# Six-layer linear attention on eight cores: the feed-up's third quarter ahead of the output projection, and another order at both ends

### What is the reference?

```python
def layer(out, l):                       # out: tokens x 128
    q, k, v = out @ Wq[l] + bq[l], out @ Wk[l] + bk[l], out @ Wv[l] + bv[l]
    Qp, Kp = favor_phi(q, omega[l]), favor_phi(k, omega[l])   # exp(+-u - |x|^2/2)
    a = causal_linear_attention(Qp, Kp, v)                    # numerator / denominator
    h1 = layer_norm(out + a @ Wo[l] + bo[l], g1[l], be1[l])
    y = relu(h1 @ W1[l] + bf1[l]) @ W2[l] + bf2[l]
    return layer_norm(h1 + y, g2[l], be2[l])

xn = layernorm(x)
result = x + six_layers(xn) + (int8_matmul(xn, weight_q) * scales + bias)
```

### What was edited?

In every step the third quarter of the feed-up, `hidden(b, 2)`, is issued before `project_out(a)` instead of after it, and the ring of banks gives `h2` its place ahead of `wo`. In the first steps the constant table is loaded before the first layer's value bias. GpSimd adds the first input residual, which needs the `bo` load, one step later and behind the work for the second block's norm. VectorE stores the first values ahead of the first exponent biases, and builds the omegas of layers 1 to 5 after the first keys are stored. The exponent biases of layers 1 to 5 are made in one go at the end of step 0 instead of in two parts (1 to 3, then 4 and 5). In the closing step PE multiplies by the states before it transposes `z1` and attends after the second half of the feed-down, and VectorE masks the scores before it normalises `z1`.

```diff
@@ ring of banks
-  ("x0", g.pre), ("warm_x0", warm_start), ("wo", g.a), ("h2", g.b), ("h3", ...
+  ("x0", g.pre), ("warm_x0", warm_start), ("wo", g.a if g.closing else None), ("h2", g.b), ("wo", g.a if not g.closing else None), ("h3", ...
@@ loads
+            sp.dma_start(cst[:, C_CAUSAL:C_ALL], const[:, C_CAUSAL:C_ALL]).then_inc(s["table_loaded"], 16)
             sp.dma_start(r[:, 0, R_BV, :], rows[0, :, 0:P].to_broadcast([P, P])).then_inc(s["bv_loaded"], 16)
-            sp.dma_start(cst[:, C_CAUSAL:C_ALL], const[:, C_CAUSAL:C_ALL]).then_inc(s["table_loaded"], 16)
@@ tensor, in a step
+                if g.closing:
+                    attend_states(g.a)
                 if g.b is not None:
                     transpose_z("z1", g.b, z1, "z1_ready", "z1_transposed")
...
-                if g.closing:
-                    attend_states(g.a)
-                    attend(g.a)
                 if g.c is not None:
                     feed_down(g.c, 1)
+                if g.closing:
+                    attend(g.a)
...
-                if g.f == 0:
-                    exp_biases(range(1, 4), X[:, 2, 0:P], "bias_rest_summed")
                 if g.b is not None:
                     hidden(g.b, 1)
+                    hidden(g.b, 2)
                 if g.a is not None and not g.closing:
                     project_out(g.a)
-                if g.b is not None:
-                    hidden(g.b, 2)
...
                 if g.i == 0:
-                    exp_biases(range(4, L), X[:, 2, P:2 * P], "bias_last_summed")
+                    exp_biases(range(1, L), X[:, 2, :], "bias_rest_summed")
@@ vector, in a step
+                if g.closing:
+                    mask_scores(g.a)
                 if g.i == 1:
-                    exp_biases(range(4, L), X[:, 2, P:2 * P], "bias_last_summed")
+                    exp_biases(range(1, L), X[:, 2, :], "bias_rest_summed")
                 if g.f == 0:
+                    store_values(g.f)
                     exp_biases(range(0, 1), B, "bias_summed")
-                    omegas(range(1, L))
...
                     normalise(z1, t1, 1, "z1_ready")
-                if g.closing:
-                    mask_scores(g.a)
...
-                if g.f is not None:
+                if g.f is not None and g.f > 0:
                     store_values(g.f)
...
                 if g.f == 0:
-                    exp_biases(range(1, 4), X[:, 2, 0:P], "bias_rest_summed")
+                    omegas(range(1, L))
@@ gpsimd
+            def input_residual(b):
+                ck.wait("z0_ready", b, 1, 1)
+                if b == 0:
+                    pool.wait_ge(s["bo_loaded"], 16)
+                g_.tensor_tensor(by_chunk(x_tok[:, b, :]), by_chunk(z0[:, b, :]), bo0[:, :].unsqueeze(1).to_broadcast(chunks),
+                                 ALU.add).then_inc(s["x0_tok"], 1)
...
-                if g.pre is not None:
-                    ck.wait("z0_ready", g.pre, 1, 1)
-                    if g.pre == 0:
-                        pool.wait_ge(s["bo_loaded"], 16)
-                    g_.tensor_tensor(by_chunk(x_tok[:, g.pre, :]), by_chunk(z0[:, g.pre, :]), bo0[:, :].unsqueeze(1).to_broadcast(chunks),
-                                     ALU.add).then_inc(s["x0_tok"], 1)
+                if g.pre == 1:
+                    input_residual(0)
+                if g.pre is not None and g.pre > 0:
+                    input_residual(g.pre)
```

More of the change, by code:

```diff
@@ L194, in build @@
         names = """bv_loaded ident_loaded table_loaded vec_loaded bo_loaded quant_loaded warm_set powers_set q_rows_summed rows_summed om_ready b_sq_ready b_lin_ready
-            coef_ready bias_summed bias_rest_summed bias_last_summed e_bias_ready e_masked_ready warmed vbd_set keep_set
+            coef_ready bias_summed bias_rest_summed e_bias_ready e_masked_ready warmed vbd_set keep_set
             stats0 mv0 vep0 rstd0 z0_ready z0_transposed x0_dim x0_tok
@@ L268, in build @@
             for what, u in (("warm_start", warm_start), ("ff", g.c), ("h3", g.c if g.c != U - 1 else None), ("v", g.f), ("warm_ff", warm_ff), ("qk", g.f),
-                            ("h0", g.b), ("l0", g.f), ("l1", g.f), ("x0", g.pre), ("warm_x0", warm_start), ("wo", g.a), ("h2", g.b), ("h3", g.b if g.b == U - 1 else None),
+                            ("h0", g.b), ("l0", g.f), ("l1", g.f), ("x0", g.pre), ("warm_x0", warm_start), ("wo", g.a if g.closing else None), ("h2", g.b), ("wo", g.a if not g.closing else None), ("h3", g.b if g.b == U - 1 else None),
                             ("warm_hidden", warm_hidden)):
@@ L527, in transpose_z @@
                 if what == "z1" and u == 0:
-                    pe.wait_ge(s["e_bias_ready"], 3)
-                    pe.wait_ge(s["e_masked_ready"], 12)
+                    pe.wait_ge(s["e_bias_ready"], 2)
+                    pe.wait_ge(s["e_masked_ready"], 8)
                 if what == "z1":
@@ L692, in key_features @@
                     if f == NB:
-                        act.wait_ge(s["e_bias_ready"], 3)
-                        act.wait_ge(s["e_masked_ready"], 12)
+                        act.wait_ge(s["e_bias_ready"], 2)
+                        act.wait_ge(s["e_masked_ready"], 8)
                 act.activation(feat[:, f % 2, 1, g, :], bank_of[("l0", "l1")[g], f][:, T:2 * T], ACT.Exp,
```

### What did one profiled run look like?

How to read it: one execution, slowest core, us unless ns; L and a number is a source line. 1 busy time by engine, 2 the same in 40 slices (tenths; PEclk the granted TensorE clock), 3 DMA queues, 4 the chain that set the end, 5 groups by cost and what they waited for, 6 DMA issues and landing times.

```text
span 327.3 us, 16744 instructions; the slowest of 8 cores (321.9 to 327.3 us)
## 1 busy us (share of the span) xinstructions
PE 300.4 (92%) x7006; PEld 251.7 (77%) x7006; DVE 241.4 (74%) x760; ACT 224.0 (68%) x546; POOL 224.1 (68%) x383
## 2 busy tenths in 40 slices
PE   7698799999999999999999999999999999999673
PEld 4486687887887887887887887887877878877563
DVE  3458789669799569789669789668678667666685
ACT  3456677687687687687687687687687687687331
POOL 5367638778687677687687696687696587675442
PEclk9769999999999999999999999999999999999998
DMA  5502211011111010110100110100110100000001
GB/s 107 190 18 33 33 41 31 18 27 22 28 46 24 26 29 16 32 46 19 31 28 18 32 46 17 34 26 19 30 41 22 34 6 2 4 2 4 18 3 49
DMA packets 11898, 10.25 MB, mean 31 GB/s; under 512 B 1328, under 2 KB 11568, under 8 KB 11824
## 3 DMA queue, kind: packets, MB, share of 16 engines
q1 hardware_dynamic: 11824, 9.19, 11.8%
HBM read 8.66 MB, written 0.52 MB: 28 GB/s over the span
## 4 chain that ended last, share of the span: by engine, by line
PE 58%; DVE 24%; POOL 7%; issue 6%; DMA 3%; SPq 1%; ACT 0%; DVEq 0%; POOLq 0%
PE G L561 11%; PE X L469 7%; PE G L390 5%; PE G L423 4%; PE G L521 4%; PE B L485 4%; DVE z L792 4%; PE G L426 3%; PE B L497 3%; PE G L394 3%; PE G L391 3%; PE B L509 3%; DVE pw L801 3%; PE G L441 3%; DVE a_tok L832 3%
## 5 line engine op out<-in xcount | busy, mean ns | idle before, releaser
L707 ACT ACTIVATE qm<-G,e_masked 128x256 f32<-128x256 f32 x192 | 76.5, 514 | 0.0
L713 ACT ACTIVATE relu<-G,vec 128x256 f32<-128x256 f32 x72 | 36.3, 505 | 40.1 <-PE G L394 40.1
L1069 POOL TENSOR_TENSOR vep<-mv,powers 128x2 f32<-128x2 f32 x52 | 10.1, 195 | 65.5 <-DVE mv L787 65.0
L561 PE MATMUL G<-w,relu 128*128 128x128 f32 x384 | 52.8, 281 | 0.2 <-issue 0.2
L561 PEld LDWEIGHTS G<-w,relu 128*128 128x128 f32 x384 | 46.6, 191 | 4.6 <-issue 4.6
L695 ACT ACTIVATE feat<-G,e_bias 128x256 f32<-128x256 f32 x48 | 20.1, 472 | 37.0 <-PE G L426 37.0
L1108 POOL COPY vbd<-vtok 32x256 f32<-32x256 f32 x96 | 40.4, 420 | 7.3 <-DVE vtok L866 2.9
L792 DVE TENSOR_SCALAR z<-t,mv,rstd 128x128 f32<-128x128 f32 x88 | 36.1, 453 | 4.8 <-POOL rstd L1071 3.0
L1071 POOL TENSOR_TENSOR rstd<-vep,powers 128x2 f32<-128x2 f32 x52 | 36.4, 700 | 4.1
L423 PE MATMUL G<-lin,coef 64*128 64x256 f32 x192 | 31.8, 407 | 0.8 <-ACT lin L670 0.3
L469 PE MATMUL X<-qm,feat 64*32 64x128 f32 x1536 | 32.3, 278 | 0.0
(11 more groups left out here) (118 smaller groups left out, 791.4 us busy)
## 6 DMA issues: line engine op xcount, KB each, us to landing
r<-in_rows SPq DMA_DIRECT2D x20, 112.0 KB, 3.0
w<-in_weights SPq DMA_DIRECT2D x15, 115.0 KB, 2.1
w<-in_weights SPq DMA_DIRECT2D x10, 115.5 KB, 2.1
w<-in_weights SPq DMA_DIRECT2D x10, 96.0 KB, 2.2
w<-in_weights SPq DMA_DIRECT2D x1, 576.0 KB, 9.8
xin<-in_x SPq DMA_DIRECT2D x4, 128.0 KB, 7.1
result<-x_tok SPq DMA_DIRECT2D x4, 128.0 KB, 1.9
r<-in_rows SPq DMA_DIRECT2D x1, 384.0 KB, 8.9
```

The source lines that it names most:

```text
L561: last = mm(to[:, n * P:(n + 1) * P], relu[:, k, n * P:(n + 1) * P], weights(c, W_2 + k * P), start=(k == 0 and n == 0), stop=(k == FB - 1 ...
L707: act.activation(qm[:, g, e, :], bank_of[("l0", "l1")[g], f][:, 0:T], ACT.Exp, bias=e_masked[:, e, f // NB, g:g + 1]).then_inc(s["q_masked ...
L713: act.activation(relu[:, k, :], bank_of[("h0", "h1", "h2", "h3")[k], b][:, 0:T], ACT.Relu, bias=vec[:, b // NB, V_BF1 + k:V_BF1 + k + 1]). ...
```

### How fast was the old version?

| | before |
|---|---|
| median of 3 runs | 329.53 us (328.64 to 329.59) |
| profiled execution, its own time | 329.08 us |
| span of its slowest core (core 3) | 327.3 us |
| spans of the 8 cores | 321.9 to 327.3 us |
| mean granted TensorE clock, core 3 / core 4 | 0.982 / 0.999 |
| span of core 4 | 321.9 us |
| busy share of PE / DVE / ACT / POOL on core 3 | 92% / 74% / 68% / 68% |

### What was expected?

The prediction took TensorE to bound the steps. About 9 us from the steps, 1.5 from the first steps and 0.5 from the closing step sum to 11 us, giving 318.5 us, between 314 and 325.

### Faster or slower?

Run time went down by 2.9%.

| | before | after |
|---|---|---|
| median, us | 329.56 (4 runs; lowest 328.64) | 319.52 (4 runs, 319.33 to 319.86) |
| ratio of the times, 95% interval | | 0.9711 [0.9683, 0.9739] |
| span of the slowest core in the profile, us | 327.3 (core 3) | 317.5 (core 4) |
| spans of the 8 cores, us | 321.9 to 327.3 | 316.6 to 317.5 |

A forecast was written before the change was run, and what follows sets the result against it.

The forecast's parts named there:

- The steps: Between 40 and 290 us: third feed-up quarter fills TensorE's wait for a_dim, 0.43 us earlier a step, about 9 us in 21.
- The first steps: Start of the kernel: without GpSimd's bo wait and the biases of layers 1 to 3 ahead, 1.5 us gained.
- the storing of the first keys: Start of the kernel: keys stored about 1.2 us earlier, first keys-by-values product able to start some 1.9 us earlier.
- the clock: Early on, the slowest core's low granted clock may end sooner, which would add to the gain; no size given.
- What is given back up to the second product: Step 0: the larger batch of biases gives back about 0.4 us of the gain at the start.
- The closing step: End of the kernel: states' product fills TensorE's 0.93 us wait for z1, but masking first delays z1; 0.5 us gained.
- The slower case: In 21 steps: third quarter's ReLU or first norm 0.6 us late, 12.6 us lost, about 331 us; chance of slower 0.06.

### Why the prediction held, and which of its terms were mis-sized

**Main cause.** The largest part of the gain is that the third feed-up quarter fills the time in which TensorE waited for `a_dim`, the attention result from VectorE that the output projection reads. With this swap alone the kernel took 324.83 us (ratio 0.9873 [0.9843, 0.9903]), and a step of the last layer 12.00 us instead of 12.30. Next come the first input residual, moved so that GpSimd no longer waits for the `bo` load ahead of the second block's norm (alone 0.9937 [0.9915, 0.9959]) and the closing step's new order (alone 0.9962 [0.9937, 0.9987]); the other changes of the first steps alone came to 0.9975 [0.9947, 1.0003], which can't be told from nothing. The four add up to 2.5%, beside the 2.9% of the whole change, within their intervals. The Trainium skill's page "PSUM — Partial Sum Buffer", section "Engine vs sequencer instructions", says that matmuls start and complete in program order and that GpSimd's queue is a strict FIFO. The traces agree: a ready product stood for 0.36 us behind one that waited, and GpSimd, whose input for the second norm was ready at 11.4 us, took its power at 13.80, behind the residual that waited until 12.61.

**The steps: right in mechanism, too large in size.** The prediction took 0.43 us for each of 21 steps, about 9 us, although the waits that it meant to fill came to 6.9 us in all. From the second to the last keys-by-values product the changed kernel gains 5.15 us in 22 steps. Three things are in the difference.

- The prediction had the keys-by-values product start 0.57 us behind the start of the output projection, held by the copy of the keys. It starts 0.64 us behind it, and with that copy cut to half (0.38 us instead of 0.65) it still does. So it is not the copy: the quarter that left had taken 0.53 us there, but the distance from the projection to its next neighbour grew from 0.47 to 0.64 us. What is saved is 0.36 us.
- The stretch from the keys to `attend` became about 0.05 us longer, and so 0.30 us a step are left.
- In the four steps in which VectorE rounds the quantised input it gains nothing (-0.11 to +0.03 us). In three of them the first feed-up quarter waits 0.35 to 0.36 us for a sum on VectorE, and with the rounding cut to one column such a step fell from 12.41 to 12.01 us. In the first of the four the cut changed nothing (12.60 us either way), and its cause is open. The prediction had counted the gain in these steps as well, from the waits of TensorE alone.

**The first steps: too small, and by another way.** The prediction counted 1.5 us: TensorE freed of the biases of layers 1 to 3, and GpSimd of the wait for `bo`. Between the slowest cores it is 3.5 us: the first keys-by-values product starts at 14.70 instead of 18.57 us, and 0.37 us are given back up to the second. The mis-sized term is the storing of the first keys: the prediction had it 1.2 us earlier, and it ended at 14.65 instead of 17.86 us, 3.2 us earlier. The wait for `bo` was the larger part: with only the residual moved the first product started at 14.28 to 15.50 us on all cores. With biases, table and omegas moved but the residual left in place it still started as late as 17.05 us; that is 1.5 us earlier than before, but by the second product nothing was left of it (29.76 us, before 29.64). Part of the time is the clock. On the slowest core before, TensorE was granted half the clock (0.50, the level of 1.2 GHz) from about 12 to 22 us, after it had been busy for 0.80 of the 2 us before 10 us, for want of the constant table. So on this core the fall of the clock cannot be put on `bo`. On the others the runs point to it: the clock fell ahead of 24 us on 17 of 32 cores in the four kernels that wait for `bo` there, and on 1 of 32 in the four that don't. The Trainium skill's page "TensorE: Matmul & The Clock Gate", section "What's actually happening", says that "the default state is throttled, and activity releases the throttle"; the trace of the slowest core agrees, with the clock back at 1.00 from 21.9 us, after TensorE had been busy without a break from 16 us on. The prediction named the clock as something that might add to the gain, but put no number to it. What is given back up to the second product is more than the 0.4 us that it allowed: on a core at the full clock, first to second product took 9.85 us before, 10.86 with biases, table and omegas moved alone, 10.60 with the residual moved alone, and 11.44 on the slowest core after.

**The closing step: 1.1 us instead of 0.5, by luck.** The prediction meant to fill a wait for `z1` of 0.93 us with the states' product. That step failed: TensorE still waits there, 0.98 us for the states in its place, and later 1.06 us for `a_dim` before the closing projection. What went is a pause of 1.71 us inside the closing `attend`, which the trace of before shows and which the prediction left out. It stood on six of the eight cores before, the slowest among them. On the two cores without it the old order took 22.84 and 22.85 us from the last keys-by-values product to the end, and with the new closing order alone that takes 23.44 to 23.66 us on every core. Without the pause the new order would have been a loss.

**The slower case did not come.** The prediction feared that the bank of the values, which now waits for the third quarter's ReLU, or the first norm would be late. Between 40 and 282 us the changed kernel's TensorE has two kinds of waits, 1.2 us for the normalised inputs of the transposes and 1.1 us for the feed-down's sum, and none for that ReLU.

**The sum.** 9 + 1.5 + 0.5 = 11 us was predicted, and 5.15 + 3.5 + 1.1, some 9.8 us, is what the slowest cores show. That the total is close is luck: one term that was too large met two that were too small. Against the core that kept the full clock before (321.9 us), the slowest core after (317.5 us) is only 4.4 us shorter. That core started its first product as early as the changed kernel does (14.63 and 14.70 us), so the gain in the first steps is there only on cores that drew a late load or a low clock.

### What carries over to other kernels?

In an engine that issues in a fixed order, work that is ready belongs ahead of work that waits; its gain is not the length of the piece moved (0.53 us here) but what the distance between its two old neighbours shrinks by (1.00 to 0.64 us), and it can vanish in steps in which another engine is full, so such steps are counted by themselves. A wait for a late load is put behind all that doesn't need that load, above all in the first microseconds, where the idle time it spreads cost TensorE its clock on many cores. A gain at the end of a program is compared on every core, since a pause that only some of them draw can pass for it. When every step's opening instruction is listed for all cores, stretches of the program can be compared without the cores that drew a bad start.

### What did the hardware show that was not expected?

In the kernel before, TensorE paused 1.45 to 1.87 us inside the closing `attend` on six of the eight cores, each time behind the 58th of 64 records; on cores 1 and 2 the 64 ran through. Over the four kernels with the old closing order it paused there for 1.44 to 2.15 us on 25 of 32 cores (behind the 60th record where the biases, table and omegas were moved), and over the four with the new order on none of 32. No semaphore released it ("issue"), but the traces have a transfer beside it: 16 KB on queue q8, whose kind the page gives as instruction. On all 25 cores this transfer ended up to 0.6 us behind the record ahead of the pause, and the pause ended 1.2 to 1.6 us after the transfer. On the seven cores of the old order that ran through it had ended 1.6 to 2.0 us ahead of that record. So TensorE's instructions arriving late fit all 32 cores. No run moved that transfer alone, so this cause is inferred and not shown, and why the transfer comes later on some cores is open.

The landing of one 64 KB load also differed from core to core more than expected: the residual behind `bo` started between 9.21 and 12.61 us on the eight cores of one run, and the core on which it came last was the slowest of that run.
